# Smaller first input blocks, a lane exchange for the first unit, and one key sum moved to GpSimd in a two-layer attention kernel

**Profiler page.** One profiled execution on the slowest core, in us unless ns is written; L12 is line 12 of the kernel. 1 busy time (PEld: TensorE's weight loads), 2 busy tenths in 40 slices (PEclk: granted clock), 3 DMA queues, 4 the chain that ended last, 5 costly groups with the idle time before them and its releaser, 6 DMA issues.

```text
span 108.8 us, 2897 instructions; the slowest of 8 cores (107.9 to 108.8 us)
## 1 busy us (share of the span) xinstructions
PE 98.2 (90%) x1092; PEld 69.2 (64%) x1092; DVE 72.1 (66%) x245; ACT 60.1 (55%) x149; POOL 51.2 (47%) x101
## 2 busy tenths in 40 slices
PE   6999794989999999999999999999799899888860
PEld 2365662575777999989999959594446457431540
DVE  5328998866751605459563779998957408998850
ACT  5041627282599492263665834280586577799950
POOL 8602867008440373959750749903997007190000
PEclk9999999999999999999999999999999999999999
DMA  3998999400000000000000000000000000000012
GB/s 76 178 280 275 322 320 298 109 3 6 0 0 0 6 6 0 0 0 6 0 0 0 0 6 0 3 0 0 6 0 6 0 6 0 3 0 0 0 30 73
DMA packets 2606, 5.49 MB, mean 50 GB/s; under 512 B 288, under 2 KB 1824, under 8 KB 2336
## 3 DMA queue, kind: packets, MB, share of 16 engines
q1 hardware_dynamic: 1872, 2.88, 9.5%
q10 hardware_dynamic: 720, 2.43, 7.5%
HBM read 5.04 MB, written 0.26 MB: 49 GB/s over the span
## 4 chain that ended last, share of the span: by engine, by line
PE 49%; DVE 21%; issue 9%; POOL 9%; ACT 5%; DMA 4%; DVEq 0%; POOLq 0%; ACTq 0%
PE PS L876 12%; PE PS L891 11%; DVE nmax L1242 6%; PE PS L725 4%; PE PS L787 4%; DMA pack_b<-in_pack_b 4%; PE PS L757 3%; POOL Qmasked L496 3%; PE PS L658 2%; ACT P L1051 2%; PE PS L675 2%; DVE absmax L1428 2%; DVE stats L1177 1%; POOL fw1q L543 1%; PE PS L862 1%
## 5 line engine op out<-in xcount | busy, mean ns | idle before, releaser
L1242 DVE TENSOR_REDUCE nmax<-PS 128x8 f32<-128x1024 f32 x16 | 19.1, 1217 | 3.9 <-PE PS L725 3.8
L1092 ACT ACTIVATE hid<-PS,pack_f 128x128 f32<-128x128 f32 (+1 forms) x48 | 16.5, 404 | 8.6 <-PE PS L876 8.4
L1051 ACT ACTIVATE P<-PS 128x1024 f32<-128x1024 f32 x16 | 15.9, 1029 | 5.4 <-PE PS L768 5.4
L876 PE MATMUL PS<-xgT,pack_g 128*128 128x128 f32 (+1 forms) x96 | 16.8, 312 | 0.0
L891 PE MATMUL PS<-pack_h,hid 128*128 128x128 f32 x128 | 16.7, 276 | 0.0
L464 POOL TENSOR_SCALAR var_eps<-moments 128x1 f32<-128x1 f32 x16 | 3.6, 227 | 27.4 <-DVE moments L1182 27.2
L891 PEld LDWEIGHTS PS<-pack_h,hid 128*128 128x128 f32 x128 | 15.6, 192 | 0.2
L876 PEld LDWEIGHTS PS<-xgT,pack_g 128*128 128x128 f32 x96 | 13.8, 191 | 0.8
L725 PE MATMUL PS<-Kmasked,Q 32*128 32x512 f32 x64 | 9.1, 639 | 1.9 <-DVE nmax L1242 1.5
L473 POOL TENSOR_TENSOR rstd<-var_eps,minus_half 128x1 f32<-128x1 f32 x16 | 9.0, 568 | 0.6
L757 PE MATMUL PS<-Qmasked,K 32*128 32x512 f32 x64 | 9.0, 633 | 0.1
(11 more groups left out here) (175 smaller groups left out, 192.9 us busy)
## 6 DMA issues: line engine op xcount, KB each, us to landing
pack_g<-in_pack_g SPq DMA_DIRECT2D x1, 1024.0 KB, 13.1
pack_h<-in_pack_h ACTq DMA_DIRECT2D x1, 1024.0 KB, 16.5
pack_j<-in_pack_j ACTq DMA_DIRECT2D x1, 706.5 KB, 12.6
pack_i<-in_pack_i SPq DMA_DIRECT2D x1, 512.0 KB, 16.6
pack_e<-in_pack_e ACTq DMA_DIRECT2D x1, 320.0 KB, 7.1
fb<-in_fb SPq DMA_DIRECT2D x1, 256.0 KB, 16.3
out_x<-yout SPq DMA_DIRECT2D x4, 64.0 KB, 2.2
pack_f<-in_pack_f SPq DMA_DIRECT2D x1, 212.0 KB, 7.1
```

The source lines that it names most:

```text
L876: mm = pe.matmul(bank("hid", g, e)[:, c * n * 128:(c + 1) * n * 128], w1[:, e, c * 128:(c + 1) * 128], xgT[g][:, :, :], start=True, stop=T ...
L1051: act.activation(P[u % 4][:, 8 * p:8 * p + 8, :], bank("turned", u, p).rearrange("p (h q) -> p h q", h=8), ACT.Exp).then_inc(exp_ready, 1)
L1092: act.activation(hid[expert(g, e) % HID_BUFFERS][:, c, 0:n, :], bank("hid", g, e)[:, c * n * 128:(c + 1) * n * 128].rearrange("p (b q) -> ...
L1242: dve.tensor_reduce(nmax[:, u, 8 * p:8 * p + 8], bank("max", u, p).rearrange("p (h k) -> p h k", h=8), AX.X, ALU.max, negate=True).then_in ...
```

**Timings so far.**

| what | value |
| --- | --- |
| time, median of 3 | 110.98 us |
| time of the profiled execution | 110.94 us |
| span in the profile, slowest core | 108.8 us (cores 107.9 to 108.8) |
| PE busy | 98.2 us, 90% |
| DVE busy | 72.1 us, 66% |
| ACT busy | 60.1 us, 55% |
| POOL busy | 51.2 us, 47% |
| granted TensorE clock of each core | 0.99 to 1.0 |
| chain that ended last | PE 49%, DVE 21%, issue 9%, POOL 9%, ACT 5%, DMA 4% |

**Computes.**

```python
def _rope(x):                       # x: (b, h, s, 8), 16 heads of 8
    inv_freq = 10000.0 ** (-jnp.arange(0, 8, 2) / 8)
    ang = jnp.arange(s)[:, None] * inv_freq[None, :]
    cos, sin = (jnp.cos(ang), jnp.sin(ang))
    x1, x2 = (x[..., 0::2], x[..., 1::2])
    return jnp.stack([x1 * cos - x2 * sin, x1 * sin + x2 * cos], axis=-1).reshape(x.shape)

# layer 0, x and ctx_1024: (32, 128, 128)
q = _layernorm(x) @ Wq;  k = ctx_1024 @ Wk;  v = ctx_1024 @ Wv
score = einsum('bhqd,bhkd->bhqk', _rope(qh), _rope(kh)) / sqrt(8)
out = softmax(score) @ vh, heads joined, @ Wo          # then a residual
# layer 0 ffn: 8 experts, top 2;  layer 1: windowed attention, then a ternary ffn
```

**Patch.** Three things change. First, the input blocks: the rotation tables of layer 0 (256 columns on 128 partitions) become 8 rows of angles and an 8x128 matrix `spread`, which a matmul multiplies out in PSUM and ScalarE copies to `rope0`; the head mask moves to the first block; the swapped weight columns leave the blocks `b` and `q` for a block `s` of their own; block `e` is split into `e` and `v`. Second, the first unit projects its keys and queries once, multiplies the one result by both tables, exchanges neighbouring partitions of the second product with `stream_shuffle`, and subtracts. Third, the sum of the last key rotation of layer 0 (`KEYS[2]`, two sequences) is made by GpSimd instead of VectorE. Along with these, the first unit's key mask is split between ScalarE and GpSimd, and there is one warm-up matmul fewer.

```diff
-    (("xn", 0), 2), (("k", 0), 1), (("q", 0), 5), (("k", 1), 2),
+    (("xn", 0), 2), (("rope", 0), 7), (("k", 0), 1), (("q", 0), 5), (("k", 1), 2),
...
 PACKS = {
-    "a": (("x0", D), ("ident", 128)),
-    "b": (("ctx0", S), ("wk0", 2 * D)),
-    "c": (("rope0", 2 * 128), ("hmask", PER_ROW), ("pick", PER_ROW)),
-    "q": (("wq0", 2 * D),),
+    "a": (("x0", D), ("ident", 128), ("hmask", PER_ROW), ("pick", PER_ROW)),
+    "b": (("ctx0", S), ("wk0", D)),
+    "r": (("angles", 2 * 128), ("spread", 128)),
+    "q": (("wq0", D),),
     "d": (("x1", D), ("ctx1", S), ("identb", 64)),
-    "e": (("x2", D), ("x3", D), ("ctx2", S), ("ctx3", S), ("wv0", D)),
+    "s": (("wk0_partner", D), ("wq0_partner", D)),
+    "e": (("x2", D), ("x3", D)),
+    "v": (("ctx2", S), ("ctx3", S), ("wv0", D)),
...
+ROWS_OF = {"r": DH}
...
         @block.sync
-            for p in "acdfgi":
+            for p in "ardefgi":
...
         @block.gpsimd
+            def mask_half(u):
+                if unseen(pool, k_ready, u + 1):
+                    pool.wait_ge(k_ready, u + 1)
+                at, n = slice(HALF_ON_ACT, PER_ROW), PER_ROW - HALF_ON_ACT
+                pool.tensor_tensor(K4[u][:, at, :], K[0][:, u, :].unsqueeze(1).broadcast_to([128, n, 128]),
+                                   hmask[:, at].unsqueeze(2).broadcast_to([128, n, 128]), ALU.mult
+                                   ).then_inc(k4_half, 1)
+            def rotated_last_k():
+                L, first, n = KEYS[2]
+                if unseen(pool, k_turning, 3):
+                    pool.wait_ge(k_turning, 3)
+                pool.tensor_tensor(K[L][:, first:first + n, :].rearrange("p b t -> p (b t)"), ktmp[2][:, 0, :],
+                                   ktmp[2][:, 1, :], ALU.add).then_inc(k_ready, 1)
...
-            inverse_std(0, 0); constants(4); norm_eps(0, 1); inverse_std(0, 1); norm_eps(0, 2); inverse_std(0, 2)
-            spread_pick(); mask_queries(0); mask_queries(1); mask_keys(2); norm_eps(0, 3); mask_keys(3)
-            inverse_std(0, 3); rotate_k1(3);
+            inverse_std(0, 0); constants(4); mask_half(0); norm_eps(0, 1); inverse_std(0, 1); norm_eps(0, 2); inverse_std(0, 2)
+            spread_pick(); mask_queries(0); mask_queries(1); rotated_last_k(); mask_keys(2); norm_eps(0, 3); inverse_std(0, 3)
+            mask_keys(3); rotate_k1(3);
...
         @block.tensor
+            def spread_rope():
+                if unseen(pe, loaded["r"], 16):
+                    pe.wait_ge(loaded["r"], 16)
+                pe.matmul(bank("rope", 0)[:, 0:256], spread, angles, start=True, stop=True).then_inc(rope_ps, 1)
...
             def project_k(j):
+                if L == 0 and j:
+                    if unseen(pe, loaded["s"], 16):
+                        pe.wait_ge(loaded["s"], 16)
...
-                for i in range(2):
+                for i in range(2 if j else 1):
...
             def project_q(u):
-                for i in range(2):
+                for i in range(2 if u else 1):
...
-            keep_warm(9, "xn", 0); project_k(0); keep_warm(1, "xn", 0); turn_xn(0); keep_warm(2, "q", 0); project_q(0)
+            keep_warm(6, "xn", 0); spread_rope(); keep_warm(1, "xn", 0); project_k(0); keep_warm(1, "xn", 0); turn_xn(0); keep_warm(2, "q", 0); project_q(0)
             keep_warm(2, "xn", 2); project_k(1); keep_warm(2, "xn", 2); scores(0); turn_xn(1); project_k(2); turn_xn(2)
...
         @block.scalar
+            def rope_out():
+                if unseen(act, rope_ps, 1):
+                    act.wait_ge(rope_ps, 1)
+                act.copy(rope0[:, :, :], bank("rope", 0)[:, 0:256].rearrange("p (a t) -> p a t", a=2)
+                         ).then_inc(rope_ready, 1)
...
             def mask_keys_act(u):
-                for i in range(PER_ROW):
+                for i in range(PER_ROW if u else HALF_ON_ACT):
...
-            first_table(); second_queue("bqejh"); xnT_out(0); mask_keys_act(0);
+            first_table(); second_queue("bqsvjh"); rope_out(); xnT_out(0); mask_keys_act(0);
...
         @block.vector
             def rotate_k(j):
+                if j == 0:
+                    dve.tensor_tensor(ktmp[j][:, :, :], bank("k", j)[:, 0:128].unsqueeze(1).broadcast_to([128, 2, 128]),
+                                      rope[L], ALU.mult).then_inc(k_turning, 1)
+                    return
...
+            def partner_k():
+                dve.stream_shuffle(kbias[0][:, 0, :], ktmp[0][:, 1, :], PARTNER).then_inc(k_partner, 1)
...
             def rotated_k(j):
+                if j == 0:
+                    dve.tensor_tensor(K[L][:, 0, :], ktmp[j][:, 0, :], kbias[0][:, 0, :], ALU.subtract
+                                      ).then_inc(k_ready, 1)
+                    return
...
+            def partner_q():
+                dve.stream_shuffle(qbias[0][:, 0, :], qtmp[0][:, 1, :], PARTNER).then_inc(q_partner, 1)
...
-            zero_values(); norm_stats(0, 0); norm_moments(0, 0); normalise(0); rotate_k(0); rotated_k(0)
-            rotate_q(0); norm_stats(0, 1); rotated_q(0); norm_moments(0, 1); rotate_k(1); rotated_k(1)
+            zero_values(); norm_stats(0, 0); norm_moments(0, 0); normalise(0); rotate_k(0); partner_k(); rotated_k(0)
+            rotate_q(0); norm_stats(0, 1); partner_q(); norm_moments(0, 1); rotated_q(0); rotate_k(1); rotated_k(1)
...
-            rotate_q(2); rotated_k(2); rotated_q(2); maxima(1, 0); maxima(1, 1); max_high(1); normalise(3)
+            rotate_q(2); rotated_q(2); maxima(1, 0); maxima(1, 1); max_high(1); normalise(3)
```

More of the change, by code:

```diff
@@ L48 @@
 KEYS_ON_ACT = (0, 1)
+HALF_ON_ACT = PER_ROW // 2
+PARTNER = [lane ^ 1 for lane in range(32)]
 B2_AFTER = 1
@@ L59 @@
 BANKS = [
-    (("xn", 0), 2), (("k", 0), 1), (("q", 0), 5), (("k", 1), 2), (("max", 0, 0), 4), (("max", 0, 1), 6),
+    (("xn", 0), 2), (("rope", 0), 7), (("k", 0), 1), (("q", 0), 5), (("k", 1), 2), (("max", 0, 0), 4), (("max", 0, 1), 6),
     (("xn", 1), 2), (("k", 2), 3), (("xn", 2), 0), (("q", 1), 5), (("v", 0), 4), (("q", 2), 2), (("mt", 0), 5),
@@ L113, in sem @@
             return ctx.enter_context(nc.semaphore(name))
-        packs = {p: sb(f"pack_{p}", [128, sum(n for _, n in parts)]) for p, parts in PACKS.items()}
+        packs = {p: sb(f"pack_{p}", [ROWS_OF.get(p, 128), sum(n for _, n in parts)]) for p, parts in PACKS.items()}
         def packed(name):
@@ L128, in build @@
         ctxT = [packed(f"ctx{s}") for s in range(B)]
-        wq, wk, wv = [split("wq0", 2), split("wq1", 2)], [split("wk0", 2), split("wk1", 2)], [packed("wv0"), packed("wv1")]
-        rope = [split("rope0", 2), split("rope1", 2)]
+        wv = [packed("wv0"), packed("wv1")]
+        wq = [[packed("wq0"), packed("wq0_partner")], [split("wq1", 2)[:, i, :] for i in range(2)]]
+        wk = [[packed("wk0"), packed("wk0_partner")], [split("wk1", 2)[:, i, :] for i in range(2)]]
+        angles, spread = packed("angles"), packed("spread")
+        rope0 = sb("rope0", [128, 2, 128])
+        rope = [rope0[:, :, :], split("rope1", 2)]
         ident, iota, hmask, picksmall, wg = (packed(name) for name in ("ident", "iota", "hmask", "pick", "wg"))
@@ L270, in build @@
         k_ps = sem("k_ps")
+        rope_ps = sem("rope_ps")
+        rope_ready = sem("rope_ready")
+        k_partner = sem("k_partner")
+        q_partner = sem("q_partner")
+        k4_half = sem("k4_half")
         k_turning = sem("k_turning")
@@ L405, in freed @@
                 return m_y_added, added(*i)
-            return {"k": k_turning, "v": v_sb, "bo": bo_ready, "gate": m_logit_sb, "ws": wstep, "fx": f_xqT_sb, "fh": f_gelu,
+            return {"rope": rope_ready, "k": k_turning, "v": v_sb, "bo": bo_ready, "gate": m_logit_sb, "ws": wstep, "fx": f_xqT_sb, "fh": f_gelu,
                     "ft": f_hqT_sb, "fy": f_out}[kind], i[0] + 1
@@ L455, in spread_pick @@
             def spread_pick():
-                if unseen(pool, loaded["c"], 16):
-                    pool.wait_ge(loaded["c"], 16)
+                if unseen(pool, loaded["a"], 16):
+                    pool.wait_ge(loaded["a"], 16)
                 pool.tensor_copy(pick[:, :, :], picksmall.unsqueeze(2).broadcast_to([128, PER_ROW, 128])
@@ L623, in turn_xn @@
                 pe.transpose(bank("xn", u)[:, 0:128], xn[u % 2][:, :], ident).then_inc(xnT_ps, 1)
+            def spread_rope():
+                if unseen(pe, loaded["r"], 16):
+                    pe.wait_ge(loaded["r"], 16)
+                for used, times in held_before(("rope", 0)):
+                    if unseen(pe, used, times):
+                        pe.wait_ge(used, times)
+                pe.matmul(bank("rope", 0)[:, 0:256], spread, angles, start=True, stop=True).then_inc(rope_ps, 1)
             def layer1_ready():
@@ L647, in project_k @@
                 if first + n > 2:
-                    if unseen(pe, loaded["e"], 16):
-                        pe.wait_ge(loaded["e"], 16)
+                    if unseen(pe, loaded["v"], 16):
+                        pe.wait_ge(loaded["v"], 16)
```

(71 more changed lines are left out.)

4 lines of the change are left out of this document (2 added, 2 removed).

**After the run.** Run time went up by 1.1%.

The change makes the kernel slower: 112.12 us (median of 9 runs) against 110.93 us, a ratio of 1.0106 with a 95% interval of 1.0075 to 1.0137. I had forecast 109.6 us. Ratios and intervals in this document leave out the executions in which the cores of one die were slowed down together or whose time lay over 1.5% above the kernel's fastest; medians do not.

The account below looks back on a forecast made before the run. Input waits and projections were taken to bound the kernel until the first scores, then VectorE until the third unit's. Gains 1.05 + 0.46 = 1.5 us, less 0.1 us slack: 110.98 - 1.4 = 109.6 us, range 108.5 to 110.8.

Parts of the forecast that it names:

- TensorE's granted clock is near full throughout, so I expect nothing from it.: Through both stretches up to 18.26 us: TensorE's clock was taken as near full, so no change was expected from it.
- The key block would land 0.7 us earlier.: Before the first scores: the first key block shrinks from 192 to 128 KB and lands 0.7 us earlier.
- The halved projections would give 0.9 us.: Before the first scores: half the first key projection saves 0.6 us, half the first query projection 0.3 us.
- The two lane shuffles at 0.28 us each: Before the first scores: two new VectorE operations, each priced like a same-size sum, cost 0.55 us together.
- First scores 1.05 us earlier.: Net claim for the stretch up to the first scores, which started at 9.35 us before: about 1.05 us earlier.
- The 0.46 us sum taken off VectorE: Between first and third unit's scores: moving the last keys' sum off saturated VectorE saves 0.46 us.
- the second stretch: From the first scores at 9.35 us to the third unit's at 18.26 us, a chain of waits nearly all VectorE.
- GpSimd would need 0.5 us for that sum.: Second stretch: the last keys' sum on GpSimd estimated at half the 1.04 us mask, with room for it.
- The rival I named: Before the first scores: the second key projection waits for partner columns; landing only at 9.35 us, the kernel ends at 111.8 us.

**Why the prediction was wrong.**

**The main cause.** The change puts a matmul that contracts over only 8 of TensorE's 128 rows (it spreads the rotation angles to all partitions) into the warm-up at the start, in place of full-width ones. TensorE starts at 1.2 GHz (a 512-column matmul takes 0.43 us), and on five of eight cores it then stayed there until about 8 us or later; before the change it was at 2.4 GHz (0.21 us) on all cores by 7.5 us. The first scores of the slowest core started at 10.31 us instead of 9.35 us, and the time is that of the slowest core. Shown by doing it alone: with three of the nine warm-up matmuls of the unchanged kernel cut to 8 rows, and nothing else changed, all eight cores were late (still at 1.2 GHz after 7.5 us) and the kernel took 112.63 us, 1.0155 times its time (1.0093 to 1.0216). With the same three on 128 rows, 120 of them zeros, none was late. In the changed kernel, filling the idle gap before the 8-row matmul left five cores late (1.0121); nine full warm-ups ahead of it left three (1.0156); without that matmul none was.

The Trainium skill, "TensorE: Matmul & The Clock Gate", Part 1, "What's actually happening", says that half rate is the default, that activity releases it, and that the moment varies from run to run. By that rule the rise differs between cores, and the traces agree: it came between about 4 and 7 us before the change. The same section puts the cost of the ramp below 1% of a typical kernel's span; here a later rise, with what followed from it, cost the measured 1.55% of the run above, and the measurement decides.

**The second cause.** GpSimd's first query mask met VectorE's normalisation of the third sequence. The 0.38 us normalisation then took 0.91 to 1.20 us, on four of eight cores after the change and on none before. TensorE waits for it. The key sum on GpSimd does not bring the two together: with that sum put back on VectorE five cores had the collision. With only the three 8-row warm-ups in the unchanged kernel four had it, so shifted start times are the likely reason; no run isolates them. Taken without the spreading matmul, the changed kernel still ran at 1.0073 (1.0031 to 1.0115); with GpSimd made to wait for that normalisation as well it ran at 0.9993 (0.9952 to 1.0034), and the stretch from the first to the third unit's scores fell from 9.55 us on five cores to 8.7 or 8.8 us on all. The Trainium skill, "SBUF — State Buffer", "Who interferes with whom", describes one port pair that VectorE and GpSimd share as a lock, which a tensor_scalar operation, as this normalisation is, can take and a reduction never needs. The trace agrees: the 1.21 us maximum beside a mask kept its time, and the normalisation ended 0.07 us after the mask.

**How the two add up.** The eight cores of the changed kernel's profiled execution separate them. Before the change the third scores came at 17.75 to 18.26 us and the spans were 107.9 to 108.8 us.

| cores after the change | third unit's scores, us | span, us |
| --- | --- | --- |
| late clock and collision (3 cores) | 19.38 to 19.58 | 109.3 to 109.6 |
| late clock alone (2) | 17.93 and 18.30 | 107.9 and 108.6 |
| collision alone (1) | 18.30 | 108.3 |
| neither (2) | 16.85 and 16.92 | 106.8 and 106.9 |

Where neither happens a core ends 1.9 us before the slowest of before, so the change does gain. Either cost alone about eats the gain; only the three cores with both are slower than any core before, and they set the time. The clock is the larger part: late cores had their first scores 1.5 us later on average than the others (9.76 against 8.30 us), and from there to the third scores a collision added 0.7 us (9.49 against 8.79 us).

Now the steps of the prediction.

- "TensorE's granted clock is near full throughout, so I expect nothing from it." This step failed, and it is the main one. The granted clock read 1.00 at 7 to 9 us on a core that ran at 1.2 GHz, since 512 columns took 0.43 us there. The rows of before had shown the same: the first key projection took 1.22 us for four matmuls, the query projection 0.68 us for four. I read that as work and not as clock.
- The spreading matmul had no term in the sum. It stood ahead of the key projection and took 1.22 us on a late core and 0.86 us on an early one, so that the projection started at 5.41 us on the slowest core (5.12 us before) and at 4.67 us on an early one.
- The key block would land 0.7 us earlier. It landed 1.1 us earlier (2.9 us after its issue, was 4.0 us).
- The halved projections would give 0.9 us. The first key projection gave its 0.6 us (0.63 us, was 1.22 us). The query projection did not give its 0.3 us on the late cores: its half took 0.63 us there, nearly as long as the whole one before (0.68 us), and that gain went into the clock. On an early core it took 0.46 us.
- The two lane shuffles at 0.28 us each: measured 0.29 us each. Right.
- First scores 1.05 us earlier. On the three cores with an early clock they came at 8.01, 8.16 and 8.74 us, near what I had summed (8.3 us), in part by luck, as the block landed 0.4 us earlier than I had taken it and the spreading matmul took time that I had not counted. The slowest core decides, and it was 0.96 us later.
- The 0.46 us sum taken off VectorE would shorten the second stretch by its full length. This step failed too; the sum gave nothing that the trace shows. With only that sum put back on VectorE, a core without late clock or collision took 8.7 us from first to third scores, as after the change. VectorE then waits for TensorE's second scores. (That kernel took 112.59 us, 0.47 us more than the changed one, but no core computed its last output later; one final store landed 1.5 us later than the others.) A saturated engine in the chain did not mean that each of its operations was on the path.
- GpSimd would need 0.5 us for that sum. It needed 0.85 us, within its slack.
- Nothing in the sum stood for GpSimd's mask holding back VectorE's normalisation; it cost 0.7 us on four cores.
- The rival I named, the block of swapped weight columns arriving late, did not decide: it landed at 6.8 us on the slowest core. It made one core wait 0.7 us in the changed kernel, and up to 0.8 us on five cores without the spreading matmul.

What stays open: without the spreading matmul and the collision I would have expected 109.6 us in every run. The best run had 109.95 us, the median 110.78 us. In five of its ten other runs the longest core had a mean granted clock of 0.978 to 0.984, which in the traces went only with a fall of TensorE back to 1.2 GHz in mid-kernel: without the spreading matmul alone, one core fell back so at 18.5 us for some 3 us and needed 7.8 us instead of 6.1 us from the third to the fourth scores. That this also happened in the runs without a trace is likely and not shown, and why a core falls back there is open. No run removes the collision while the 8-row matmul stays. Also, the 1.0073 and the 0.9993 come from two separate sets of runs, each against its own runs of the kernel before, so how much of their difference is the collision is not pinned down to a tenth of a per cent.

**What to carry to other kernels.**

Let warm-up matmuls on TensorE use all its rows: here three on 8 rows, or one useful matmul on 8 rows among them, left the engine at half rate for microseconds, and warm-ups padded with zero rows to 128 did not. (Padding the useful matmul itself was tried in a run that decided nothing.) Read the level from the duration of a known matmul on every core; the granted clock read 1.00 at both levels before the first rise and 0.50 after a fall. Before a change that shifts GpSimd's work against VectorE's, look at which VectorE operations will start at the same moment as a long one on GpSimd: a 0.38 us normalisation became 1.2 us here.

**What the runs showed of the hardware.**

- Rows used, not values, counted for the rise of TensorE's clock: three 512-column matmuls on 8 rows made eight of eight cores late, the same three with 120 rows of zeros none.
- A late core lost much more than the narrow matmul lasts: the 1.22 us matmul, over by 5.3 us, was followed by 1.2 GHz until about 8 to 10 us on five cores, as the durations of their warm-ups show.
- TensorE could also fall back, with a granted clock of 0.50, on three of the 80 cores traced. With the three 8-row warm-ups in the unchanged kernel, core 4 was at 2.4 GHz by 5.3 us (0.38 us for a warm-up), waited 1.41 us for the query weights, and ran at 1.2 GHz again until after 10.2 us. With the spreading matmul padded to 128 rows, core 2 fell back after a wait of 2.83 us, while core 4, which had waited 1.83 us, did not. Without the spreading matmul, core 0 fell back at 18.5 us, 0.8 us after scores that had followed 1.46 us of idle time, as on the other cores, which did not fall back.
- GpSimd's mask held the 0.38 us normalisation back for up to 0.8 us although the normalisation is recorded as starting 0.07 us earlier; a start 0.14 us earlier was enough on another core.
- A 128x128 lane shuffle took 0.29 us on VectorE, as long as an addition of that size.
